# Mixing, expert and scan work of a state-space and expert layer: new places in the order of each engine

## The diff under test

A step's list has 32 places instead of 16 and two tables say what stands where; a scan stands at each even place. Of the mixing, combine moves from behind scan 4 to behind scan 2 (place 4), residual1 to place 7, and normalise2 and mask_first to places 15 and 19. Seven of the twelve expert tiles, instead of five, run beside the mixing step of their own sequence, and five instead of seven in the step after it. The C projection and all of the dt work stand in the step ahead, for which the dt ring has three slots. GpSimd adds six pairs of states instead of seven; the two last states are added singly to the sum of the pair.

```diff
-ADDS = GROUPS - 1
+ADDS = GROUPS - 2
...
-EARLY_TILES = 5
+EARLY_TILES = 7
 LATE_TILES = TILES - EARLY_TILES
...
+PLACES = 2 * STATES
+AT = {"c": 31, "combine": 4, "o": 7, "x2": 7, "cen": 9, "sq": 8, "var": 13, "rstd": 12, "xn2": 15, "h2": 14,
+      "gate": 20, "mask": 19, "second": 23, "tile": 19, "relu": 19, "late_tile": 2, "late_relu": 0, "dt": 23,
+      "dt_abs": 22, "dt_exp": 24, "dt_relu": 26, "dt_ln": 25, "dt_sum": 29, "b": 16, "b_copy": 12, "u": 8,
+      "u_copy": 28, "scale": 17, "residual": 18}
+MULT_AT = {0: 28, 1: 0, 2: 0, 3: 5, 4: 11, 5: 18, 6: 17, 7: 26}
+ADD_AT = {1: 9, 2: 10, 3: 17, 4: 19, 5: 27, 6: 31}
...
-DT_RING = 2
+DT_RING = 3
...
+        def places(name, n):
+            return range(AT[name], AT[name] + 2 * n, 2)
...
-                for s in range(STATES):
+                for s in range(PLACES):
...
-                    if mix and s == 2:
-                        c_projection(j)
-                    if mix and s == 5:
+                    if mix and s == AT["o"]:
                         out_projection(j)
...
-                    if rest and s < LATE_TILES:
-                        expert_tile(f, EARLY_TILES + s)
-                    if mix and s == 11:
-                        gate(j)
-                    if mix and s >= STATES - EARLY_TILES:
-                        expert_tile(j, s - (STATES - EARLY_TILES))
-                    if i + 2 < BATCH and s == 13:
-                        dt_projection(i + 2, j)
-                    if i == LAST and s == 14:
-                        c_projection(LAST)
+                    if mix and s == AT["gate"]:
+                        gate(j)
+                    if i + 2 < BATCH and s == AT["dt"]:
+                        dt_projection(i + 2, j)
+                    if s == AT["c"]:
+                        c_projection(i)
+                    if rest and s in places("late_tile", LATE_TILES):
+                        expert_tile(f, EARLY_TILES + places("late_tile", LATE_TILES).index(s))
+                    if i + 2 < BATCH and s == AT["b"]:
                         b_projection(i + 2, f)
+                    if mix and s in places("tile", EARLY_TILES):
+                        expert_tile(j, places("tile", EARLY_TILES).index(s))
...
             def last_sum():
...
-                nc.vector.tensor_tensor(s_acc[:], s_acc[:], s_ring[:, (GROUPS * i + g) % S_RING],
-                                        ALU.add).then_inc(last_added, 1)
-                dve.wait_ge(last_added, 1)
-                nc.vector.tensor_tensor(s_sum[:], s_acc[:, 0], s_acc[:, 1], ALU.add).then_inc(sum_done, 1)
+                q = STATES * BATCH - 1
+                dve.wait_ge(scan_done, q + 1)
+                dve.wait_ge(sum_part, 2 * BATCH)
+                nc.vector.tensor_tensor(s_sum[:], s_sum[:], s_ring[:, (q // PAIR) % S_RING, PAIR - 1],
+                                        ALU.add).then_inc(sum_done, 1)
...
+                for s in range(PLACES):
+                    for g in DVE_GROUPS:
+                        if s == MULT_AT[g]:
+                            multiply(i, g)
+                    if s % 2 == 0:
+                        scan(i, s // 2)
...
+                    if mix and s == AT["combine"]:
                         combine(j)
+                    if mix and s == AT["x2"]:
                         residual1(j)
+                    if mix and s == AT["xn2"]:
                         normalise2(j)
+                    if mix and s == AT["mask"]:
                         mask_first(j)
+                    if i + 2 < BATCH and s == AT["dt_sum"]:
+                        dt_sum(i + 2, misc)
+            last_sum()
...
             def sum_pair(i):
...
-                nc.gpsimd.tensor_tensor(s_sum[:], s_acc[:, 0], s_acc[:, 1], ALU.add).then_inc(sum_done, 1)
+                nc.gpsimd.tensor_tensor(s_sum[:], s_acc[:, 0], s_acc[:, 1], ALU.add).then_inc(sum_part, 1)
+
+            def add_state(i, k):
+                q = STATES * (i + 1) - PAIR + k
+                pool.wait_ge(sum_part, 2 * i + 1 + k)
+                pool.wait_ge(scan_done, q + 1)
+                nc.gpsimd.tensor_tensor(s_sum[:], s_sum[:], s_ring[:, (q // PAIR) % S_RING, k],
+                                        ALU.add).then_inc(sum_part if k == 0 else sum_done, 1)
...
-                    if s == 0 and scanning and i > 0:
-                        add(i - 1, GROUPS - 1)
-                        sum_pair(i - 1)
+                    if s == 0 and i > 0:
+                        add_state(i - 1, 1)
...
+                    if s == PLACES - 1:
+                        sum_pair(i)
+                        add_state(i, 0)
```

More of the change, by code:

```diff
@@ L155, in adaln_kernel @@
         bu_dve, bu_pool, added, sum_done = sem("bu_dve"), sem("bu_pool"), sem("added"), sem("sum_done")
-        last_added = sem("last_added")
+        sum_part = sem("sum_part")
         c_mm, cs_done, y_done, o_mm = sem("c_mm"), sem("cs_done"), sem("y_done"), sem("o_mm")
@@ L401, in _ @@
                 j, f = i - 1, i - 2
-                mix, rest = 0 <= j < BATCH, 0 <= f
-                for s in range(STATES):
-                    if i == 0 and s == 1:
+                mix, rest = 0 <= j, 0 <= f
+                for s in range(PLACES):
+                    if i == 0 and s == 3:
                         b_projection(1, f)
                         dt_projection(1, j)
-                    if mix and s == 2:
-                        c_projection(j)
-                    if mix and s == 5:
+                    if mix and s == AT["o"]:
                         out_projection(j)
-                    if mix and s == 7:
+                    if mix and s == AT["cen"]:
                         centre2(j)
-                    if mix and s == 8:
+                    if mix and s == AT["var"]:
                         variance2(j)
-                    if i + 2 < BATCH and s == 8:
-                        b_projection(i + 2, f)
-                    if rest and s < LATE_TILES:
-                        expert_tile(f, EARLY_TILES + s)
-                    if mix and s == 11:
-                        gate(j)
-                    if mix and s >= STATES - EARLY_TILES:
-                        expert_tile(j, s - (STATES - EARLY_TILES))
-                    if i + 2 < BATCH and s == 13:
-                        dt_projection(i + 2, j)
-                    if i == LAST and s == 14:
-                        c_projection(LAST)
+                    if mix and s == AT["gate"]:
[7 more added lines that the diff above has]
+                    if i + 2 < BATCH and s == AT["b"]:
+                        b_projection(i + 2, f)
+                    if mix and s in places("tile", EARLY_TILES):
+                        expert_tile(j, places("tile", EARLY_TILES).index(s))
             last_steps()
@@ L584, in _ @@
                 j, f = i - 1, i - 2
[L585 to L588, removed]
+                mix, rest = 0 <= j, 0 <= f
+                for s in range(PLACES):
+                    q = STATES * i + s // 2 + A_RING - 1
+                    if s % 2 == 0 and q < STATES * BATCH:
                         decay(q)
-                    if i == 0 and s == 2:
+                    if i == 0 and s == 5:
                         copy_b(1, b_bank)
-                    if i == 0 and s == 3:
+                    if i == 0 and s == 7:
                         dt_absolute(1, misc)
@@ L596, in _ @@
                         dt_logarithm(1)
-                    if rest and s < LATE_TILES:
-                        relu(f, EARLY_TILES + s)
-                    if mix and s == 7:
+                    if rest and s in places("late_relu", LATE_TILES):
+                        relu(f, EARLY_TILES + places("late_relu", LATE_TILES).index(s))
+                    if mix and s == AT["sq"]:
                         square2(j)
-                    if rest and s == 7:
+                    if rest and s == AT["scale"]:
                         scale_net(f)
-                    if mix and s == 9:
+                    if mix and s == AT["rstd"]:
                         rstd2(j)
-                    if mix and s == 10:
+                    if mix and s == AT["h2"]:
                         modulate2(j)
-                    if mix and s >= STATES - EARLY_TILES:
-                        relu(j, s - (STATES - EARLY_TILES))
-                    if i + 2 < BATCH and s == 10:
+                    if i + 2 < BATCH and s == AT["b_copy"]:
                         copy_b(i + 2, b_bank)
-                    if i + 1 < BATCH and s == 12:
+                    if mix and s in places("relu", EARLY_TILES):
+                        relu(j, places("relu", EARLY_TILES).index(s))
+                    if i + 1 < BATCH and s == AT["u_copy"]:
                         copy_u(i + 1)
-                    if i + 2 < BATCH and s == 14:
+                    if i + 2 < BATCH and s == AT["dt_abs"]:
                         dt_absolute(i + 2, misc)
-                    if i + 2 < BATCH and s == 15:
```

(77 more changed lines are left out.)

## The computation

```python
A_disc = jnp.exp(-jnp.exp(A_log)[None, None] * dt[..., None])
Bx = Bp[:, :, None, :] * dt[..., None] * xs[..., None]
def step(s, inp):
    A_t, Bx_t = inp
    s = A_t * s + Bx_t
    return (s, s.sum(-1))
...
y = C * ssum + D_param * xs
return jnp.einsum('btd,ed->bte', y, W_out) * jax.nn.silu(z)
```

## Baseline

| what | value |
|---|---|
| median of the timed runs | 350.44 us |
| the profiled execution: its own time, its span | 352.17 us, 350.3 us |
| TensorE busy (584 matmul passes) | 270.4 us, 77% |
| VectorE busy | 263.2 us, 75% |
| GpSimd busy | 228.1 us, 65% |
| ScalarE busy | 218.5 us, 62% |
| mean granted clock of TensorE | 0.903 of full |
| chain that ended last, by engine | PE 58%, ACT 17%, DVE 14%, issue 7% |
| one matmul (two passes) in the chain of waits, in most of its pieces | 0.86 us |
| one relu (L557), one decay (L495) | 0.688 us, 0.689 us |

### Profiler output for the unedited kernel

One profiled execution on the slowest core, in us unless ns is written; L12 is line 12 of the kernel. 1 busy time (PEld: TensorE's weight loads), 2 busy tenths in 40 slices (PEclk: granted clock), 3 DMA queues, 4 the chain that ended last, 5 costly groups with the idle time before them and its releaser, 6 DMA issues.

```text
span 350.3 us, 2606 instructions
## 1 busy us (share of the span) xinstructions
PE 270.4 (77%) x584; PEld 109.1 (31%) x584; DVE 263.2 (75%) x352; ACT 218.5 (62%) x349; POOL 228.1 (65%) x118
## 2 busy tenths in 40 slices
PE   3298484400579997998899699979969995999995
PEld 3143230000114332442344244324413441443441
DVE  2867256999998997799989989978996999722000
ACT  1125878657367857877786687678675667435442
POOL 1411150599999989959997997999699867500100
PEclk9999986555569998999999999989996999899999
DMA  7950850674453316350752453153415000000000
GB/s 208 338 229 4 275 204 2 242 245 159 140 181 115 130 60 213 120 177 13 229 188 89 123 211 126 57 213 128 171 37 174 2 0 30 1 0 0 30 2 30
DMA packets 16048, 42.87 MB, mean 122 GB/s; under 512 B 1632, under 2 KB 6112, under 8 KB 15904
## 3 DMA queue, kind: packets, MB, share of 16 engines
q1 hardware_dynamic: 15744, 42.28, 35.6%
q10 hardware_dynamic: 288, 0.42, 0.4%
HBM read 40.34 MB, written 2.36 MB: 122 GB/s over the span
## 4 chain that ended last, share of the span: by engine, by line
PE 58%; ACT 17%; DVE 14%; issue 7%; POOL 2%; DMA 1%; ACTq 0%; DVEq 0%; POOLq 0%
PE bank L364 22%; PE bank L373 19%; DVE s_ring L745 4%; PE bank L349 3%; PE bank L328 3%; ACT bank L495 2%; POOL s_acc L866 2%; ACT g_ring L557 2%; ACT h L549 2%; PE bank L336 2%; PE bank L332 2%; DVE bu_ring L732 2%; ACT net_sb L564 2%; DVE x_norm L782 1%; DVE dt_ring L705 1%
## 5 line engine op out<-in xcount | busy, mean ns | idle before, releaser
L745 DVE TENSOR_TENSOR_SCAN s_ring<-bank,bu_ring 128x512 f32<-128x512 f32 x128 | 152.3, 1214 | 18.1 <-ACT bank L495 17.6
L866 POOL TENSOR_TENSOR s_acc<-s_acc,s_ring 128x1024 f32<-128x1024 f32 x47 | 110.6, 2353 | 18.4 <-DVE s_ring L745 16.9
L557 ACT ACTIVATE g_ring<-bank,cols_sb 128x512 f32<-128x512 f32 x96 | 66.1, 688 | 65.7 <-PE bank L364 65.6
L364 PE MATMUL bank<-h,w_sb 128*128 128x512 f32 x192 | 102.7, 626 | 0.0
L373 PE MATMUL bank<-g_ring,w_sb 128*128 128x512 f32 x192 | 99.4, 602 | 0.0
L495 ACT ACTIVATE bank<-dt_ring,a_neg 128x512 f32<-128x512 f32 x128 | 87.5, 689 | 14.2 <-DVE s_ring L745 13.8
L846 POOL TENSOR_TENSOR bu_ring<-b_rep,u_two 128x1024 f32<-128x1024 f32 x24 | 56.6, 2362 | 0.1
L364 PEld LDWEIGHTS bank<-h,w_sb 128*128 128x128 f32 x192 | 38.2, 199 | 49.2 <-issue 47.7
L373 PEld LDWEIGHTS bank<-g_ring,w_sb 128*128 128x128 f32 x192 | 36.1, 193 | 51.6 <-issue 41.8
L732 DVE TENSOR_TENSOR bu_ring<-b_rep,bank 128x1024 f32<-128x1024 f32 x40 | 48.0, 1200 | 0.0
L866 POOL TENSOR_TENSOR s_acc<-s_ring 128x1024 f32<-128x1024 f32 x8 | 18.9, 2359 | 15.8 <-DVE s_ring L745 15.8
(11 more groups left out here) (97 smaller groups left out, 258.3 us busy)
## 6 DMA issues: line engine op xcount, KB each, us to landing
b_rep<-b_dram SPq DMA_DIRECT2D x64, 512.0 KB, 4.5
x_res<-in_xT SPq DMA_DIRECT2D x1, 2048.0 KB, 11.7
outT<-out_sb SPq DMA_DIRECT2D x8, 256.0 KB, 2.1
s_ring<-in_x SPq DMA_DIRECT2D x3, 512.0 KB, 8.7
w_sb<-in_w SPq DMA_DIRECT2D x2, 768.0 KB, 7.4
s_ring<-in_x SPq DMA_DIRECT2D x2, 256.0 KB, 3.8
wmod_sb<-in_wmod ACTq DMA_DIRECT2D x1, 384.0 KB, 4.2
b_dram<-b_sb SPq DMA_DIRECT2D x8, 32.0 KB, 4.1
```

The source lines that it names most:

```text
L364: nc.tensor.matmul(hidden_bank(n), w1_sb[:, e, m * 128:(m + 1) * 128], h2[:, e], start=True, stop=True).then_inc(hid_mm, 1)
L557: nc.scalar.activation(g_ring[:, n % G_RING], hidden_bank(n), ACT.Relu, bias=col("b1", t)).then_inc(hid_done, 1)
L745: nc.vector.tensor_tensor_scan(s_ring[:, group % S_RING, n % PAIR], bank[:, q % A_RING, :], bu_ring[:, group % BU_RING, n % PAIR], 0.0, AL ...
L866: nc.gpsimd.tensor_tensor(s_acc[:], first, s_ring[:, (GROUPS * i + g) % S_RING], ALU.add).then_inc(added, 1)
```

## On the chip

Change in run time: -2.6%.

The change is faster, by less than forecast. The kernel after takes 342.17 us (median of 4 runs, 339.66 to 343.78), the kernel before 350.74 us in the same comparison; the ratio on record is 0.9739, with a 95% interval of 0.9704 to 0.9773 (the quotient of these two medians, 0.9756, lies in it). The forecast of 339 us was 3 us too low and its range of 331 to 348 us held the time. The profiled execution took 341.88 us, 10.3 us less than that of the kernel before.

The account below looks back on a forecast made before the run. No engine is full, each waits in turn; the new steps were expected to be bound by VectorE. 350.4 - 8 (steps) - 3.4 (tail) = 339 us, with 331 to 348 us in 8 of 10 cases.

Parts of the forecast that it names:

- the bound of the new step: Steps after the change: bound by VectorE with some waits left, about 31.3 us late on, 1.5 us saved.
- The 30.5 us that was added up for it: VectorE's work in a step before the change: 16 scans, five products and seven smaller operations, about 30.5 us.
- The late decays: In a step, VectorE idles mainly for ScalarE's decays, 3.3 us, late because ScalarE's relus wait for TensorE.
- The steps, 8 us: Steps between first scan and tail: six steps counted at 1.3 us saved each, 8 us.
- The 32.8 us from which it started: Length of one step of the kernel before, read from its timeline as 252.88 - 220.08 us.
- Its load was forecast to stay near 29 us: GpSimd in a step: one add of 2.355 us gives way to two half adds, load near 29 us.
- The way to a slower kernel: GpSimd's list becomes the limit, combine waits, seven steps each 1.2 us longer: 355 us; chance of slower 0.11.
- The tail, 3.4 us: After the last scan: five late tiles instead of seven ahead of the gate, four matmuls of 0.86 us fewer, 3.4 us.

## Looking back

### Why the prediction was right on the time, and where it was not

**Main cause.** TensorE stood idle at set places of its list for results that other engines make from its own earlier matmuls, and the change put independent tiles into these waits or brought the results sooner. It took 1.85 us out of a step at full clock, 31.35 us before and 29.5 after. A step has 31 matmuls at 0.858 us on TensorE, 26.6 us, and the rest is waits. In the table, centre2 and variance2 are the two matmuls of the second norm, with ScalarE's square between them; h2 is the normed and modulated result that the gate and the tiles read; the C projection waits for dt_sum, the end of the dt chain; late tiles belong to the sequence before, early tiles to the sequence that is being mixed. Start to start, beyond the rate of the queue, in us:

| kernel | around centre2 and variance2 | variance2 to the first matmul on h2 | C projection | gate and first tiles | sum | step |
|---|---|---|---|---|---|---|
| before | 1.03 | 2.93 | 0.41 | 0.35 | 4.7 | 31.3 |
| after | 0.28 | 2.47 | 0 | 0.10 | 2.9 | 29.5 |
| after, centre2 behind the last late tile | 1.03 | 2.57 | 0 | 0.11 | 3.7 | 30.3 |
| after, five early tiles | 0.28 | 2.47 | 1.71 | 0.10 | 4.6 | 31.2 |
| after, dt chain's end in the next step | 0.29 | 2.47 | 1.52 | 0.10 | 4.4 | 31.0 |
| before, centre2 ahead of the last late tile | 0.42 | 3.15 | 0.41 | 0.35 | 4.3 | 31.0 |

That 26.6 us and the sum give the step is arithmetic, for starts are all counted, and does not show that TensorE is the bound. A single move does: with centre2 alone put back behind the last late tile, a step took 30.32 us instead of 29.49, the 0.85 us of its row, and VectorE, with more idle time than before, did not absorb it. The chain of waits agrees: in the changed kernel it is on TensorE for all of a step but the 3.2 us from variance2 to h2, in the kernel before it was off TensorE for 5.3 and 6.1 us. The gain has these parts on TensorE: a late tile now stands between centre2 and variance2 and fills the wait for the square (0.75 us), h2 comes sooner after variance2 (0.46), the C projection finds dt_sum done (0.41), and less is lost between the gate and the first tiles, where the first tile now stands ahead of the gate (0.25). The second and the last of these were not tried by themselves. The parts aren't independent. Taking back one of them in the changed kernel gave 346.19 us (centre2), 346.71 us (dt chain) and 350.03 us (seven early tiles), against 342.17: together more than the whole gain of 8.6 us. Seven early tiles and the dt chain inside the step guard the same wait, and without either of them it was not the 0.41 us of the kernel before that came back at the C projection and behind it, but 1.71 and 1.52 us. In these two kernels the chain of waits runs for some 11 us of a step through ScalarE's and VectorE's lists, so TensorE is not the only list that can hold this kernel.

**What bounds the kernel.** The prediction said that no engine is full and that each waits in turn, with TensorE waiting in the mixing and dt chain. That the lost time lay in those waits was right. It then named VectorE as the bound of the new step, at 31.3 us. That step failed as a mechanism: centre2's place moved on TensorE alone gave 0.83 us more in a step, and VectorE's idle time in it grew from 1.06 to 1.79 us, so VectorE's list was not what held it. Its work is close all the same: 28.43 us busy in a step of 29.49. The 30.5 us that was added up for it was too much as well, for a step of 29.49 us came: instructions that follow one another overlap in the profile, and three scans in a row take 3.44 us where three times 1.215 would be 3.65.

**The late decays.** The prediction led from TensorE's waits by way of relus and decays to VectorE. The scans' waits for decays did go, 17.6 to 0.5 us in all, but they were a symptom. With five early tiles the scans wait 0.5 us for decays as well, and the kernel takes 350.03 us.

**The steps, 8 us.** The stretch of the scans is 7.6 us shorter in the profiles, so this term was right in size. It is right in part by luck, since two misses cancel: 1.85 us of waits less in a step, where 1.3 to 1.5 was forecast, but some steps lose time to the clock, for which the forecast had no term. The 32.8 us from which it started was itself one of the two steps in which the clock fell; at full clock the step took 31.35 us, about what was forecast for the changed kernel. In three of the four comparable steps of the kernel after the granted clock fell to half at the wait for h2, and they took 31.2 us, not 29.5; before, it fell in two of four (32.8, not 31.35).

**GpSimd.** Its load was forecast to stay near 29 us in a step, and it measures 28.4 in three of four steps (27.5 in the fourth, whose bounds hold one instruction fewer), against 28.2 before. The way to a slower kernel, combine stuck behind GpSimd's sums, did not come about: VectorE waited 0.7 us for GpSimd in all combines together, and 3.0 us once, ahead of the last sum. The single sums themselves brought nothing: with the last pair summed as before the kernel took 341.81 us. A sum of half width takes 1.27 us, a little more than half of 2.355.

**The tail, 3.4 us.** This term is the one that was mis-sized; 1.6 us came (46.9 to 45.3 us from the end of the last scan). The last gate did come 3.1 us closer, most of it by the two tiles: with five early tiles it starts 17.3 us after the last scan, against 14.8. But with them gone, nothing but that gate stood behind variance2, TensorE idled 2.95 us, and the gate and the matmul behind it ran in 2.08 and 1.67 us, where 1.12 and 1.02 us are usual. From the gate on, the tail became 1.5 us longer. The prediction had seen that TensorE may idle there, and gave it no price. With the remaining tile put ahead of the gate the kernel took 338.89 us, 3.3 us less.

**Left open.** Why the clock fell in some steps and not in others that had the same 2.20 us of idle time ahead of them was not tested. It is the same with the last gate: behind 2.95 us of idle time it took 2.08 us in the changed kernel, but 1.13 us in the profile of the kernel with the last pair summed as before. So the slower clock of the tail is not a fixed cost of the new order. Mixing two to three states sooner was not run by itself, so its own share, in the steps or in the first h2 (ready for TensorE at 99.8 us instead of 103.9), is not known.

The method agrees with the Trainium skill, Perfetto Trace Analysis, section Optimization Strategy, which says to find the gaps of the engine that one optimises for, and what each was waiting for. Here the gap in front of variance2, 0.69 us behind the square, led to the move that changed a step by 0.83 us, where the engines' busy shares (TensorE 77%, VectorE 75%) could not tell which of them held it.

### What to carry to other kernels

Where several in-order engines feed one another, write one engine's list as its number of instructions at the rate of its queue and the surplus between starts. That shows what each wait costs on this engine, but it adds up to the period on every engine, so it does not name the bound. For that, follow the chain of waits through one step, and move one instruction on one engine alone: if the step changes by the wait that this makes or fills, that engine's list holds it, even if another shows more idle time in front of its costliest instruction. Then place independent work into each wait by name. A wait that costs nothing now (0.15 us at the C projection) can be kept small by the very work that one means to move, so price a move by when the engine will arrive, not by the wait that the old trace shows; and where work is taken from ahead of a dependent matmul, price the idle time and the slower clock that may follow it.

### What the runs showed of the hardware

TensorE's granted clock fell to half after waits as short as 2.2 us in the steps compared, and once, early on, after 1.99 us. In the kernel after, the first tile waited 2.20 us in each step; the gate behind it then took 1.02 us in one step and 1.91 us in another. A step in which it fell was 1.4 to 1.7 us longer, nearly as much as the whole reordering gained. The two levels, 1.2 and 2.4 GHz, are those of the Trainium skill, TensorE: Matmul & The Clock Gate, section What's actually happening, and the trace agrees: matmuls of two passes took 1.02 us or about 2.07 us. The four executions of the kernel after range over 4.1 us, and the time goes with the mean granted clock: 339.66 us at 0.909, 341.88 and 342.46 us at 0.900, 343.78 us at 0.892. So one profile of each kernel can't be compared by spans to better than that; steps at full clock agree within 0.02 us (31.34 and 31.36, or 30.33, 30.32 and 30.32).
